# Layer norm and RMS norm moved, pair by pair, into the attention between them

**Profile.** One profiled execution on the slowest core, in us unless ns is written; L12 is line 12 of the kernel. 1 busy time (PEld: TensorE's weight loads), 2 busy tenths in 40 slices (PEclk: granted clock), 3 DMA queues, 4 the chain that ended last, 5 costly groups with the idle time before them and its releaser, 6 DMA issues. The chain is left out here.

```text
span 1775.3 us, 33085 instructions
## 1 busy us (share of the span) xinstructions
PE 1599.1 (90%) x13486; PEld 1360.9 (77%) x13486; DVE 922.6 (52%) x1926; ACT 726.8 (41%) x1335; POOL 405.7 (23%) x430
## 2 busy tenths in 40 slices
PE   5978999999999969999999999689789849999498
PEld 3656888888888848888888888669667638887397
DVE  6874444343535454343434444674499964454743
ACT  4653434343444334434353434332256523332421
POOL 2012020010210030110200200260188853321600
PEclk9988999999999989999999999889899969999699
DMA  3021010010000030000100100100300000000001
GB/s 100 1 62 46 1 48 1 7 43 1 25 13 1 1 107 1 25 25 1 48 2 1 37 1 1 51 19 0 75 1 1 1 32 27 2 3 2 1 1 47
DMA packets 48462, 38.23 MB, mean 22 GB/s; under 512 B 10626, under 2 KB 45384, under 8 KB 48200
## 3 DMA queue, kind: packets, MB, share of 16 engines
q1 hardware_dynamic: 48328, 36.30, 6.9%
HBM read 34.20 MB, written 2.10 MB: 20 GB/s over the span
## 5 line engine op out<-in xcount | busy, mean ns | idle before, releaser
L939 DVE TENSOR_REDUCE att_rmax<-psum 128x6 f32<-128x390 f32 (+1 forms) x96 | 49.2, 512 | 401.4 <-PE psum L771 401.4
L914 ACT ACTIVATE att_q_sb<-psum,split_cols 128x512 f32<-128x512 f32 x128 | 88.1, 688 | 295.8 <-PE psum L807 295.1
L852 PE MATMUL psum<-att_wo_hi,att_ot_hi 128*128 128x256 f32 x512 | 149.4, 292 | 2.8 <-DVE att_ot_lo L968 2.8
L852 PE MATMUL psum<-att_wo_lo,att_ot_hi 128*128 128x256 f32 x512 | 144.8, 283 | 0.0
L852 PE MATMUL psum<-att_wo_hi,att_ot_lo 128*128 128x256 f32 x512 | 144.8, 283 | 0.0
L835 PE MATMUL psum<-att_pt,att_v_sb 128*128 128x128 f32 x1024 | 122.2, 278 | 1.0 <-ACT att_pt L923 1.0
L835 PEld LDWEIGHTS psum<-att_pt,att_v_sb 128*128 128x128 f32 x1024 | 116.8, 192 | 3.2 <-issue 1.5
L917 ACT ACTIVATE att_k_sb<-psum,split_cols 128x512 f32<-128x512 f32 x128 | 88.2, 689 | 71.4 <-PE psum L807 71.4
L807 PE MATMUL psum<-split_feat_hi,att_wqk_hi 128*128 128x512 f32 x256 | 105.5, 412 | 12.8 <-DVE att_pt L933 12.8
L977 DVE TENSOR_TENSOR g_x_res<-psum,g_x_res 128x256 f32<-128x256 f32 x128 | 54.3, 424 | 110.6 <-PE psum L852 77.7
L721 POOL CAST att_wqk_hi<-w_stage_qk 128x512 fp32r<-128x512 f32 x28 | 17.2, 613 | 401.7 <-PE psum L807 398.9
(11 more groups left out here) (294 smaller groups left out, 4042.5 us busy)
## 6 DMA issues: line engine op xcount, KB each, us to landing
ln_wo<-in_L_xattn_wo SPq DMA_DIRECT2D x2, 2048.0 KB
w_stage_qk<-in_L_xattn_wq SPq DMA_DIRECT2D x32, 128.0 KB, 2.2
w_stage_qk<-in_L_xattn_wk SPq DMA_DIRECT2D x32, 128.0 KB, 2.5
w_stage_vo<-in_L_xattn_wv SPq DMA_DIRECT2D x8, 512.0 KB, 3.8
w_stage_vo<-in_L_xattn_wo SPq DMA_DIRECT2D x8, 512.0 KB, 4.0
c_ctx_tok<-in_ctx SPq DMA_DIRECT2D x4, 512.0 KB, 5.3
g_x_res<-in_x SPq DMA_DIRECT2D x4, 512.0 KB, 8.6
m_w<-in_L_xattn_w_fc SPq DMA_DIRECT2D x2, 1024.0 KB, 6.1
```

Of the source, the lines that this page charges most:

```text
L852: mm = pe.matmul(o_ps[p % 2], a, b, start=(h == 0 and t == 0), stop=(not last and h == HG - 1 and t == 2))
L914: act.activation(q_sb[:, h, :], q_ps[:, :], ACT.Identity, bias=G.cols[:, i - 1, head:head + 1]).then_inc(q_ready, 1)
L939: dve.tensor_reduce(rmax[:, a:b], s_ps[group][:, :, :], X_AXIS, ALU.max).then_inc(max_done, 1)
```

**Timings so far.**

| what | before |
|---|---|
| median of 3 runs | 1775.13 us (1770.52 to 1775.52) |
| the profiled execution's own time | 1776.97 us |
| its span in the trace | 1775.3 us |
| mean granted TensorE clock | 0.948 |
| busy share PE, DVE, ACT, POOL | 90%, 52%, 41%, 23% |

**Task.**

```python
# end of layer 2
return (x - mu) * jax.lax.rsqrt(var + EPS) * gamma + beta
...
# layer 3 (16 heads of 16; x = context tokens, latents = output of layer 2)
residual = latents
h = jnp.concatenate([x, latents], axis=1)
q = (latents @ q_w + q_b).reshape(b, k_len, NH, DH)
kv = (h @ kv_w + kv_b).reshape(b, p + k_len, NH, DH, 2)
kmat, v = (kv[..., 0], kv[..., 1])
attn = jnp.einsum('bkhd,bnhd->bhkn', q, kmat) / DH
...
attn = jax.nn.softmax(attn.astype(jnp.float32), axis=-1).astype(q.dtype)
attn_out = jnp.einsum('bhkn,bnhd->bkhd', attn, v).reshape(b, k_len, H)
attn_out = attn_out @ out_w + out_b + residual
out = rmsnorm(attn_out, postnorm_w)
out = jax.nn.gelu(out @ mlp_w1 + mlp_b1) @ mlp_w2 + mlp_b2
return out + residual
```

**Patch.** Both norms become steps of the attention's pipeline: in step t, pair t+4 gets its layer-norm statistics, pair t+3 is transposed, and pair t-4 goes through the RMS norm and the split into high and low parts. The transposes use the bank of the values (`f_ps`, `r_ps`). Gamma, beta and the bias of the output projection are now three GpSimd operations per pair. The MLP weights are loaded during the layer 2 attention, and split at steps 3, 6, 9 and 12. The attention's loop gains steps in front and behind (t from -3, or -4, on). The copies of the key and value weights go from VectorE to ScalarE, and keys and queries of pair 0 into the loop.

```diff
@@ -1211,12 +1211,17 @@
     name = lambda n: A[f"L3_xattn_{n}"]
     w = Operands()
     w.wq, w.wkv, w.wo = m.sb("wq3", [P, KT, D]), m.sb("wkv3", [P, KT, 2 * D]), m.sb("wo3", [P, KT, D])
-    w.rows, w.o_bias = m.sb("rows3", [6, P]), m.sb("o_bias3", [P, D])
+    w.rows, w.o_bias, w.affine = m.sb("rows3", [12, P]), m.sb("o_bias3", [P, D]), m.sb("affine3", [P, 2, D])
     w.mask, w.mask_t = m.sb("mask3", [P, TOK], I32), m.sb("mask_t3", [T, B], I32)
...
+               (w.rows[6:8, :], A["L2_xattn_gamma"].rearrange("(k p) -> k p", p=P)),
+               (w.rows[8:10, :], A["L2_xattn_beta"].rearrange("(k p) -> k p", p=P)),
+               (w.rows[10:12, :], name("postnorm_w").rearrange("(k p) -> k p", p=P)),
+               (w.affine[:, 0, :], A["L2_xattn_gamma"].rearrange("(o n) -> o n", o=1).partition_broadcast(P)),
+               (w.affine[:, 1, :], A["L2_xattn_beta"].rearrange("(o n) -> o n", o=1).partition_broadcast(P)),
...
-def phase_latent_attention(nc, A, G, w, dst, loads=()):
+def phase_latent_attention(nc, A, G, w, feat_hi, feat_lo, splits):
...
+    SPLIT_AT = (3, 6, 9, 12)
...
+        masked, keep = w.mask[:, :].bitcast(F32), m.sb("keep", [P, B])
...
+        RING = 8
+        attn = m.sb("attn", [P, RING, D])
+        ln_stats, ln_mv, ln_rstd = m.sb("ln_stats", [P, 6]), m.sb("ln_mv", [P, 2, 2]), m.sb("ln_rstd", [P, 2])
+        rms_stats, rms_mv, rms_rstd = m.sb("rms_stats", [P, 6]), m.sb("rms_mv", [P, 2, 2]), m.sb("rms_rstd", [P, 2])
+        ln_out, rms_out, raw = m.sb("ln_out", [P, 2, D]), m.sb("rms_out", [P, D]), m.sb("raw", [P, KT, P])
...
+        f_ps, r_ps = (v_ps[:, n, :].rearrange("p (k n) -> p k n", k=KT) for n in range(2))
...
+                    pool.wait_ge(f_moved, p + 1)
+                    pool.wait_ge(masked_done, 1)
...
-                def residual(p):
-                    pool.tensor_tensor(dst[:, p, :], G.x_res[:, p, :], w.o_bias[:, :], ALU.add).then_inc(bias_added, 1)
-
-                pool.wait_ge(masked_done, 1)
-                choose(0)
-                choose(1)
-                pool.wait_ge(keep_done, 2)
-                pool.wait_ge(bias_done, 1)
-                for t in range(PAIRS):
-                    weigh(t)
+                def invert_ln(p):
+                    pool.wait_ge(ln_aggr, p + 1)
+                    if p >= 2:
+                        pool.wait_ge(ln_done, p - 1)
+                    r = ln_rstd[:, p % 2:p % 2 + 1]
+                    pool.tensor_scalar(r, ln_mv[:, p % 2, 1:2], 1e-6, None, ALU.add).then_inc(ln_eps, 1)
+                    pool.wait_ge(ln_eps, p + 1)
+                    pool.tensor_tensor(r, r, G.minus_half[:, 0:1], ALU.pow).then_inc(ln_ready, 1)
+
+                def latents(p):
+                    pool.wait_ge(ln_done, p + 1)
+                    pool.tensor_tensor(G.x_res[:, p, :], ln_out[:, p % 2, :], w.affine[:, 0, :], ALU.mult).then_inc(scaled, 1)
+                    pool.wait_ge(scaled, 2 * p + 1)
+                    pool.tensor_tensor(G.x_res[:, p, :], G.x_res[:, p, :], w.affine[:, 1, :], ALU.add).then_inc(scaled, 1)
+                    pool.wait_ge(scaled, 2 * p + 2)
+                    pool.tensor_tensor(attn[:, p % RING, :], G.x_res[:, p, :], w.o_bias[:, :], ALU.add).then_inc(bias_added, 1)
+
+                def invert_rms(p):
+                    pool.wait_ge(rms_aggr, p + 1)
+                    if p >= 2:
+                        pool.wait_ge(rms_done, p - 1)
+                    r, mean, var = rms_rstd[:, p % 2:p % 2 + 1], rms_mv[:, p % 2, 0:1], rms_mv[:, p % 2, 1:2]
+                    pool.tensor_tensor(r, mean, mean, ALU.mult).then_inc(rms_step, 1)
+                    pool.wait_ge(rms_step, 3 * p + 1)
+                    pool.tensor_tensor(r, r, var, ALU.add).then_inc(rms_step, 1)
+                    pool.wait_ge(rms_step, 3 * p + 2)
+                    pool.tensor_scalar(r, r, 1e-6, None, ALU.add).then_inc(rms_step, 1)
+                    pool.wait_ge(rms_step, 3 * p + 3)
+                    pool.tensor_tensor(r, r, G.minus_half[:, 0:1], ALU.pow).then_inc(rms_ready, 1)
+
+                def weight_low(n):
+                    raw_w, hi_w, lo_w = splits[n]
+                    pool.wait_ge(w_high, n + 1)
+                    pool.tensor_tensor(lo_w, raw_w, hi_w.bitcast(F32), ALU.subtract)
+
+                for t in range(-4, PAIRS + 3):
+                    if there(t - 1):
+                        weigh(t - 1)
                     if there(t + 2):
                         choose(t + 2)
-                    residual(t)
+                    if there(t + 4):
+                        invert_ln(t + 4)
+                    if there(t + 3):
+                        if t == -3:
+                            pool.wait_ge(bias_done, 1)
+                        latents(t + 3)
+                    if there(t - 3):
+                        invert_rms(t - 3)
+                    if t in SPLIT_AT:
+                        weight_low(SPLIT_AT.index(t))
...
+                    pe.wait_ge(f_moved, p + 4)
...
+                def turn_features(t):
+                    ahead, behind = t + 3, t - 4
+                    if t > -3:
+                        pe.wait_ge(f_moved, t + 3)
+                    if t > 0:
+                        pe.wait_ge(v_done, 2 * min(t, PAIRS))
+                    if there(ahead):
+                        pe.wait_ge(ln_done, ahead + 1)
+                        for k in range(KT):
+                            mm = pe.transpose(f_ps[:, k, :], ln_out[:, ahead % 2, k * P:(k + 1) * P], G.ident[:, :])
+                    if there(behind):
+                        pe.wait_ge(rms_done, behind + 1)
+                        for k in range(KT):
+                            mm = pe.transpose(r_ps[:, k, :], rms_out[:, k * P:(k + 1) * P], G.ident[:, :])
+                    mm.then_inc(f_psum, 1)
...
-                keys(0)
-                queries(0)
-                pe.wait_ge(bias_done, 1)
-                for t in range(PAIRS + 3):
+                for t in range(-3, PAIRS + 4):
+                    if t == 1:
+                        pe.wait_ge(bias_done, 1)
                     if there(t - 1):
                         scores(t - 1)
                         values_in(t - 1)
@@ -1432,6 +1501,7 @@
                         context(t - 2)
                     if there(t - 1):
                         turn_max(t - 1)
+                    turn_features(t)
...
+                def move_features(t):
+                    ahead, behind = t + 3, t - 4
+                    act.wait_ge(f_psum, t + 4)
+                    if there(ahead):
+                        for k in range(KT):
+                            a = act.activation(G.feat_f[:, k, ahead * P:(ahead + 1) * P], f_ps[:, k, :], ACT.Identity,
+                                               bias=cols[:, 8 + k:9 + k], scale=cols[:, 6 + k:7 + k])
+                    if there(behind):
+                        if behind:
+                            act.wait_ge(low_done, behind)
+                        for k in range(KT):
+                            a = act.activation(raw[:, k, :], r_ps[:, k, :], ACT.Copy, scale=cols[:, 10 + k:11 + k])
+                    a.then_inc(f_moved, 1)
+                    if there(behind):
+                        act.wait_ge(f_moved, t + 4)
+                        act.activation(feat_hi[:, :, behind * P:(behind + 1) * P], raw[:, :, :], ACT.Copy).then_inc(hi_done, 1)
+
+                def weight_high(n):
+                    raw_w, hi_w, _ = splits[n]
+                    act.activation(hi_w, raw_w, ACT.Copy).then_inc(w_high, 1)
+
+                for k in range(KT):
+                    kv = w.wkv[:, k, :].rearrange("p (c w) -> p w c", w=2)
+                    act.activation(wk[:, k, :], kv[:, 0, :], ACT.Copy).then_inc(w_ready, 1)
+                    act.activation(wv[:, k, :], kv[:, 1, :], ACT.Copy).then_inc(w_ready, 1)
                 act.wait_ge(cols_done, 1)
                 act.wait_ge(keep_done, 2)
-                move_keys(0)
-                for t in range(PAIRS + 1):
+                for t in range(-3, PAIRS + 4):
                     if there(t - 1):
                         move_values(t - 1)
+                    move_features(t)
+                    if there(t - 1):
                         exponent(t - 1)
                     if there(t + 1):
                         move_keys(t + 1)
+                    if t in SPLIT_AT:
+                        weight_high(SPLIT_AT.index(t))
...
-                    dve.tensor_tensor(dst[:, p, :], o_ps, dst[:, p, :], ALU.add).then_inc(x_done, 1)
+                    dve.tensor_tensor(attn[:, p % RING, :], o_ps, attn[:, p % RING, :], ALU.add).then_inc(x_done, 1)
+                    dve.wait_ge(x_done, p + 1)
+                    dve.bn_stats(rms_stats[:, :], attn[:, p % RING, :]).then_inc(rms_sum, 1)
+                    dve.wait_ge(rms_sum, p + 1)
+                    if p >= 2:
+                        dve.wait_ge(rms_ready, p - 1)
```

(109 more changed lines are left out.)

**Estimate beforehand.** The prediction took TensorE to bound the attention steps and the two norms to be its idle time. Its terms: 1775 - 20 - 21 + 10 + 4 = 1748 us, range 1737 to 1764.

**After the run.** The edit saved 1.2% of the run time.

The changed kernel takes 1751.11 us (median of 4 runs, 1746.76 to 1759.38), the kernel before 1773.39 us beside it: a ratio of 0.9881, with a 95% interval of 0.986 to 0.9902: faster by 1.2%, clear of noise. Its mean granted clock is 0.959, its busy shares PE 91%, DVE 52%, ACT 42%, POOL 24%.

A forecast was written before the change was run, and what follows sets the result against it.

The forecast's parts named there:

- In front of the attention: Layer 3, before the first scores: scores about 20 us after the grouped attention, for 40.7; 20 us less.
- Behind it: After layer 3's attention: only the last pair's norm stays, about 8 us for 28.8; 21 us less.
- The transposes: Attention steps on TensorE: four added transposes per pair, estimated at 0.65 us; 16 steps cost 10 us.
- The weight splits: Attention steps: four weight low parts of 2.4 us hold VectorE up as they do now; 4 us allowed.
- The strongest way to the other side: Attention steps: GpSimd's chain and quarrel with VectorE set 13 us a step, time near 1780 us; slower 0.04.

**Why the prediction was right, and which terms were off.**

The main cause is that two stages in which TensorE mostly stood idle are gone. With both norms inside the attention the stretch from the layer 2 attention to the last MLP takes 211.8 us for 240.5, and the kernel 1751.11 us for 1773.39. The forecast was 1748 us, from 20 us won in front, 21 behind, 10 paid for transposes and 4 for weight splits. Its mechanism held: the norms were idle time of TensorE, and TensorE still sets the steps (it is busy for all of the 10.8 us of a step without a split).

- **In front of the attention** 20 us were forecast and 19.5 measured: the first scores come 21.2 us after the layer 2 attention, for 40.7. With the layer norm alone moved it was 21.3, and the kernel took 1759.63 us for 1773.48.
- **Behind it** 21 us were forecast and 22.6 measured: 14.8 us from the last context product to the MLP, for 37.4. With the RMS norm and the split alone moved it was 14.8 again, and the kernel took 1762.0 us. The two parts win 15.6 and 11.1 us of the stage, nearly the whole of 28.7: they do not need each other. (In the kernel with the layer norm alone one step took 2.5 us more at a lower granted clock, 0.70.)
- **The transposes** were mis-sized: 0.65 us a step and 10 us in all were forecast, at most 4.8 measured, which is all that the steps grew with the weight splits moved to where they disturb nothing. There the steps that hold both norms last 10.79 us for 10.35, 0.44 more, and those with one norm 10.57. With each transpose issued twice, steps with both norms grew by 0.43 to 0.46 us once more: 0.11 us for one. Transposes that follow each other overlap; a single record of 0.27 us, and half of it, are too much for one.
- **The weight splits** were put at 4 us, by the hold of VectorE that the old RMS stage showed; 4.8 were measured, by moving them to the last steps. The hold is there: a vector subtraction of 0.42 us lasts 2.24 beside GpSimd's 2.37. But it is one of two ways to pay. With GpSimd's part begun only after that subtraction, a step still took 12.35 us, because the layer norm's rstd then came late; where no layer norm was left it took 10.57. A step pays for GpSimd's 2.37 us if they hold VectorE, or if something behind them in GpSimd's list is waited for.
- **Not foreseen** were 3.8 us in the first and the last step. The first maxima start 3.35 us after their scores, for 1.24, since VectorE, in order, first waits for rstd; with the layer norm alone moved it was 3.35 again, with the RMS norm alone 1.24. And the last step is 1.7 us longer, at a mean granted clock of 0.87 from 1631 to 1641 us, between TensorE's two levels of 1.2 and 2.4 GHz. This second part need not be a cost of the work: with the splits moved to the last steps the same step ran at 1.00, and the part behind it took 17.0 us for 14.8 at a lower clock. From the last maxima to the MLP, where most of this cancels, 24.6 us are left of 45.6: the 21 of the forecast.
- **The strongest way to the other side**, GpSimd's list setting the step at 13 us, did not come: it is busy 95.5 of 175.8 us, about 6.5 of 10.8 in a step without a split, where 8 were forecast, and only the steps with a split feel it.

The terms add up: 19.5 and 22.6 won, 4.8, 4.8 and 3.8 paid, 28.7 us. That the growth of the steps, 13.4 us, comes so near the 14 forecast is in part luck: the transposes were put 5 us too high, and the 3.8 us were not in the sum. The measured median fell by 22.3 us only. In the profiled execution, the longest of the four, VectorE stood still for 15.55 us in the first MLP, outside the change. Run once more, the kernel took 1747.71 us, for 1773.38 before: 25.7 us less. Why the medians fell by less than the 28.7 us of the profiled stage stays open.

The Trainium skill, in "SBUF — State Buffer", section "Who interferes with whom", says that a vector instruction with two SBUF inputs contends with a GpSimd instruction that reads SBUF, and that a `tensor_reduce` never does. The trace agrees: the subtraction was held (2.24 us for 0.42), while the maxima took 2.35 us beside GpSimd's 2.37 us subtraction as they do alone.

**What to carry to other kernels.**

A stage between two barriers, in which the bounding engine is busy for less than half of the time, can be worth about its whole idle time when its work is spread over the steps of a neighbouring pipeline: here 19.5 of 22.8 us in front and 22.6 for 21.8 behind, less the 13.4 us that the steps grew. Each such stage can be priced by itself from the windows. Price what the bounding engine gets in addition by the growth of a step, not by the length of single records. Put long instructions of a side engine where nothing behind them in its own list, and nothing of an engine that they hold up, is waited for: moving the same four splits from steps 3 to 12 into steps 12 to 15 made the steps 4.8 us shorter.

**What the runs showed of the hardware that was not expected.**

VectorE's cast of 0.43 us lasted 15.55 us in one execution: it began in the middle of GpSimd's additions and ended at 1182.37 us, when the last of them (1172.29 and 9.80 us) was through. In the other profiled executions of the same code the two engines took turns, and the cast took 1.0 us. By these times the wait spanned many instructions of the other engine, not one; it was seen once, and what brought it about is open.

"SBUF — State Buffer" in the Trainium skill says, in the section "Who interferes with whom", of a vector instruction in a two-port mode, which a cast can enter, and GpSimd that whoever issues first gets the shared ports for the whole instruction; the 15.55 us are more than any single instruction of GpSimd there, so the measurement goes further than the page.

The second step, with the same instructions, took 8.96 us at a granted clock of 1.00 in some kernels and 11.5 at a mean of 0.70 in others. The windows from the first maxima to the second, first of the change, then of the kernel with its splits moved to late steps (columns as above):
```profile
1468.10:1477.10 9.00, 6.00 (x97) 5.37 (x99) 5.40 (x12) 4.19 (x8) 8.04 (x14) 1.00 0.01 3
```
```profile
1454.60:1466.10 11.50, 8.68 (x97) 7.72 (x99) 5.51 (x11) 4.23 (x8) 8.04 (x14) 0.70 0.01 2
```
In both TensorE stood idle for 2.7 us at the start of this step, waiting for the first maxima; in one its clock then fell towards the lower of its two levels, 1.2 GHz, in the other it stayed at 2.4. Both profiled executions of the change had the short step; of each other kernel there is one profile, so whether the 2.5 us are chance or belong to a kernel is open. A stage compared between two profiles carries them, which is why the step distances were taken from the second maxima on.
